# Norming all rows of a mixture of experts under its last expert, and the last expert's own rows apart

## What was changed

The last iteration of the experts' loop is written out, so that the last expert has code of its own. The tile of the copy and constant experts that stood behind each expert moves one place forward, so that none is left behind the last. When the adds of the last expert but one have landed, all sums are loaded, and they are measured, normed and stored while the last expert is still being worked. A norm's root is taken for 8 tiles at a time instead of 4, and 3 of each 8 tiles are normed by GpSimd instead of ScalarE. The last expert's answers no longer go through `sums`: the rows of its own tokens are gathered from `sums` by 4 indirect DMAs, GpSimd adds the weighted bias to them, VectorE adds the weighted product, and the 4 tiles are measured and normed in SBUF. After all 8 blocks of the output are stored, 4 indirect DMAs scatter them over their rows of the output.

```diff
+    LAST = MLPS - 1
+    ALL_ADDS = 16 * (LAST * (ST + 1) + 1)
+    PAIRS = BLOCKS // 2
+    PAIR = 2 * TPK
+    POOLS = (3, 6, 7)
+    rows, bias = x[:, 0], plain[:, 0]
+    sums = tokens.x3
...
-        with eng.Fori(1, MLPS // 2) as e:
+        with eng.Fori(1, MLPS // 2 - 1) as e:
             for i in range(2):
                 body(e, i)
+        for i in range(2):
+            body(MLPS // 2 - 1, i)
...
+    def is_last(s, i):
+        return isinstance(s, int) and s * 2 + i == LAST
+    def act_tile(t):
+        return t % PAIR not in POOLS
+    def pair(n):
+        return slice(n * PAIR, (n + 1) * PAIR)
...
-        sp.wait_ge(sent, 16 * MLPS * (ST + 1))
+        sp.wait_ge(sent, ALL_ADDS)
         for n in range(BLOCKS):
             tokens.load_sums(sp, d, n)
+        for n in range(BLOCKS):
+            sp.wait_ge(act_normed, sum(act_tile(t) for t in range((n + 1) * TPK)))
+            sp.wait_ge(pool_normed, sum(not act_tile(t) for t in range((n + 1) * TPK)))
+            out = d["out"][n * BLK:(n + 1) * BLK, :].rearrange("(p t) c -> p t c", p=P)
+            sp.dma_start(out, sums[:, n * TPK:(n + 1) * TPK]).then_inc(out_done, 16)
+        sp.wait_ge(out_done, 16 * BLOCKS)
...
-        scale(MLPS - 1, (MLPS - 1) % 2)
+        act.wait_ge(sent, ALL_ADDS)
+        for t in range(ST):
+            act.activation(bias[:, t, 0:DIM], b2[:, LAST % 2], ACT.Copy, scale=coef[:, LAST % 2, t:t + 1])\
+               .then_inc(bias_scaled, 1)
+        act.wait_ge(eps_set, 1)
+        for n in range(PAIRS):
+            act.wait_ge(aggr, (n + 1) * PAIR)
+            act.activation(std[:, pair(n)], moments[:, pair(n), 1], ACT.Sqrt, bias=eps[:, 0:1]).then_inc(std_done, 1)
+            act.wait_ge(rstd_done, n + 1)
+            for t in range(n * PAIR, (n + 1) * PAIR):
+                if act_tile(t):
+                    act.activation(sums[:, t], sums[:, t], ACT.Identity, bias=shift[:, t:t + 1], scale=rstd[:, t:t + 1])\
+                       .then_inc(act_normed, 1)
+        act.wait_ge(last_aggr, ST)
+        act.activation(last_std[:], last_moments[:, :, 1], ACT.Sqrt, bias=eps[:, 0:1]).then_inc(last_std_done, 1)
+        act.wait_ge(last_rstd_done, 1)
+        for t in range(ST):
+            act.activation(y[:, LAST % 2, t], y[:, LAST % 2, t], ACT.Identity, bias=last_shift[:, t:t + 1],
+                           scale=last_rstd[:, t:t + 1]).then_inc(last_normed, 1)
...
-        for n in range(MLPS):
+        for n in range(LAST):
             i = n % 2
             if n > 0:
-                pool.wait_ge(sent, 16 * n * (ST + 1))
-                add_plain(n)
                 pool.wait_ge(sent, 16 * (n * (ST + 1) + 1))
+                add_plain(n + 1)
+                pool.wait_ge(sent, 16 * (n * (ST + 1) + 2))
             pool.wait_ge(to_ready, n + 1)
             for t in range(ST):
                 pool.wait_ge(y_scaled, n * ST + t + 1)
                 pool.sem_inc(pool_seen, 1)
                 add(y[:, i, t], to[:, i, t:t + 1])
-            pool.wait_ge(sent, 16 * ((n + 1) * (ST + 1) - (n == 0)))
+            pool.wait_ge(sent, 16 * (n + 1) * (ST + 1) + (16 if n > 0 else -16))
             pool.sem_inc(y_free, 1)
             if n == 0:
-                add_plain(0)
+                for part in range(2):
+                    add_plain(part)
+        pool.wait_ge(to_ready, LAST + 1)
+        for t in range(ST):
+            pool.indirect_dma_start(out=rows[:, t, 0:DIM], out_offset=None, in_=d["sums1"][0:TOKENS, :],
+                                    in_offset=bass.IndirectOffsetOnAxis(ap=to[:, LAST % 2, t:t + 1].bitcast(U32), axis=0),
+                                    bounds_check=TOKENS - 1, oob_is_err=False).then_inc(gathered, 16)
+        pool.wait_ge(gathered, 16 * ST)
+        for t in range(ST):
+            pool.wait_ge(bias_scaled, t + 1)
+            pool.tensor_tensor(rows[:, t, 0:DIM], rows[:, t, 0:DIM], bias[:, t, 0:DIM], ALU.add).then_inc(based, 1)
+        for n in range(PAIRS):
+            pool.wait_ge(rstd_done, n + 1)
+            for t in range(n * PAIR, (n + 1) * PAIR):
+                if not act_tile(t):
+                    pool.tensor_scalar(sums[:, t], sums[:, t], rstd[:, t:t + 1], shift[:, t:t + 1], ALU.mult, ALU.add)\
+                        .then_inc(pool_normed, 1)
+        pool.wait_ge(out_done, 16 * BLOCKS)
+        for t in range(ST):
+            pool.wait_ge(last_normed, t + 1)
+            pool.sem_inc(pool_seen, 1)
+            pool.indirect_dma_start(out=d["out"], out_offset=bass.IndirectOffsetOnAxis(
+                ap=to[:, LAST % 2, t:t + 1].bitcast(U32), axis=0), in_=y[:, LAST % 2, t], in_offset=None,
+                bounds_check=TOKENS - 1, oob_is_err=False).then_inc(last_out, 16)
+        pool.wait_ge(last_out, 16 * ST)
...
+        def measure(t):
+            if t % TPK == 0:
+                dve.wait_ge(tokens.sums_in[t // TPK], 16)
+            dve.bn_stats(stats[:, t], sums[:, t]).then_inc(stat, 1)
+        def summarize(n):
+            for t in range(n * TPK, (n + 1) * TPK):
+                dve.wait_ge(stat, t + 1)
+                dve.bn_aggr(moments[:, t], stats[:, t]).then_inc(aggr, 1)
+        def scale(n):
+            dve.wait_ge(std_done, n + 1)
+            dve.reciprocal(rstd[:, pair(n)], std[:, pair(n)]).then_inc(rstd_step, 1)
+            dve.wait_ge(rstd_step, n + 1)
+            dve.scalar_tensor_tensor(out=shift[:, pair(n)], in0=moments[:, pair(n), 0], scalar=-1.0,
+                                     in1=rstd[:, pair(n)], op0=ALU.mult, op1=ALU.mult).then_inc(rstd_done, 1)
+        def block_of_sums(n):
+            for t in range(n * TPK, (n + 1) * TPK):
+                measure(t)
+            summarize(n)
+        def last_sums(t):
+            i = LAST % 2
+            if t == 0:
+                dve.wait_ge(y_free, LAST + 1)
+            dve.wait_ge(based, t + 1)
+            dve.wait_ge(y_ready, LAST * ST + t + 1)
+            dve.scalar_tensor_tensor(out=y[:, i, t], in0=PY[t % 2][:], scalar=coef[:, i, t:t + 1], in1=rows[:, t, 0:DIM],
+                                     op0=ALU.mult, op1=ALU.add).then_inc(y_done, 1)
+        def last_norm():
+            for t in range(ST):
+                dve.wait_ge(y_done, LAST * ST + t + 1)
+                dve.bn_stats(last_stats[:, t], y[:, LAST % 2, t]).then_inc(last_stat, 1)
+            for t in range(ST):
+                dve.wait_ge(last_stat, t + 1)
+                dve.bn_aggr(last_moments[:, t], last_stats[:, t]).then_inc(last_aggr, 1)
+            dve.wait_ge(last_std_done, 1)
+            dve.reciprocal(last_rstd[:], last_std[:]).then_inc(last_rstd_step, 1)
+            dve.wait_ge(last_rstd_step, 1)
+            dve.scalar_tensor_tensor(out=last_shift[:], in0=last_moments[:, :, 0], scalar=-1.0, in1=last_rstd[:],
+                                     op0=ALU.mult, op1=ALU.mult).then_inc(last_rstd_done, 1)
+        def add_bias(n, i, t):
...
-                    sums(n - 1, 1 - i, t)
+                    add_bias(n - 1, 1 - i, t)
...
+                if is_last(s, i) and f in (FC - 3, FC - 2):
+                    for t in range(2):
+                        measure((f - FC + 3) * 2 + t)
...
+        dve.memset(eps[:], LN_EPS).then_inc(eps_set, 1)
         over_experts(dve, body, plain_destinations)
-        for t in range(ST):
-            sums(MLPS - 1, (MLPS - 1) % 2, t)
...
+        summarize(0)
+        block_of_sums(1)
+        last_sums(0)
+        scale(0)
+        block_of_sums(2)
+        last_sums(1)
+        block_of_sums(3)
+        scale(1)
+        block_of_sums(4)
+        last_sums(2)
+        block_of_sums(5)
+        last_sums(3)
+        scale(2)
+        block_of_sums(6)
+        block_of_sums(7)
+        scale(3)
+        last_norm()
```

More of the change, by code:

```diff
@@ L2153, in experts @@
     w1_high, w1_low = (over.sb(f"w1_{half}", [P, CD, FFN], F32R) for half in ("high", "low"))
+    eps = over.sb("eps", [P, 1])
+    stats, last_stats = over.sb("stats", [P, TILES, 6]), over.sb("last_stats", [P, ST, 6])
+    moments, last_moments = over.sb("moments", [P, TILES, 2]), over.sb("last_moments", [P, ST, 2])
+    std, rstd, shift = (over.sb(n, [P, TILES]) for n in ("std", "rstd", "shift"))
+    last_std, last_rstd, last_shift = (over.sb("last_" + n, [P, ST]) for n in ("std", "rstd", "shift"))
+    LAST = MLPS - 1
[5 more added lines that the diff above has]
+    sums = tokens.x3
     x_in = [a.sem(f"x_in{i}") for i in range(2)]
@@ L2157, in experts @@
                            "h_cut", "h_left", "y_ready", "y_done"))
+    eps_set, gathered, bias_scaled, based, stat, aggr, std_done, rstd_step, rstd_done, act_normed, pool_normed, out_done = (
+        a.sem(n) for n in ("eps_set", "gathered", "bias_scaled", "based", "stat", "aggr", "std_done", "rstd_step", "rstd_done",
+                           "act_normed", "pool_normed", "out_done"))
+    last_stat, last_aggr, last_std_done, last_rstd_step, last_rstd_done, last_normed, last_out = (
```

(21 more changed lines are left out.)

## The computation

```python
h = jnp.einsum('ech,efh->ecf', dm, fc1_weight) + fc1_bias[:, None, :]
h = jax.nn.gelu(h, approximate=False)
out_mlp = jnp.einsum('ecf,ehf->ech', h, fc2_weight) + fc2_bias[:, None, :]
expert_out = jnp.concatenate([out_zero, out_copy, out_const, out_mlp], axis=0)
gathered = expert_out[e_flat, slot]
w = g_flat * keep.astype(g_flat.dtype)
combined = (gathered * w[:, None]).reshape(N, TOP_K, Hd).sum(axis=1)
gate_sums = w.reshape(N, TOP_K).sum(axis=1, keepdims=True)
out = combined / jnp.where(gate_sums > 0, gate_sums, 1.0)
...
x = _layernorm(x + _L1_ffn_ref(x, ...), axis=-1)
```

## Where the time went without the edit

| | |
|---|---|
| median of 3 runs | 1937.18 us (1932.23 to 1944.54) |
| profiled execution | 1937.26 us, span 1935.5 us |
| mean granted TensorE clock | 0.951 |
| PE busy | 1803.4 us (93%) |
| DVE busy | 1428.7 us (74%) |
| ACT busy | 1123.6 us (58%) |
| POOL busy | 516.7 us (27%) |

### One profiled run, no edit

One profiled execution on the slowest core, in us unless ns is written; L12 is line 12 of the kernel. 1 busy time (PEld: TensorE's weight loads), 2 busy tenths in 40 slices (PEclk: granted clock), 3 DMA queues, 4 the chain that ended last, 5 costly groups with the idle time before them and its releaser, 6 DMA issues. The chain is left out here.

```text
span 1935.5 us, 34744 instructions
## 1 busy us (share of the span) xinstructions
PE 1803.4 (93%) x12658; PEld 1174.7 (61%) x12658; DVE 1428.7 (74%) x2812; ACT 1123.6 (58%) x2228; POOL 516.7 (27%) x662
## 2 busy tenths in 40 slices
PE   8979999999999999799999979999999968999992
PEld 4545444444444444488888855555565557999992
DVE  7869999999999999276777555566576454666663
ACT  4634888888888888523322215455454523555554
POOL 5750000333000001132232112113424253444441
PEclk9976999999999999899999969999999888999996
DMA  4883844564435402113454265545555333556645
GB/s 167 288 247 44 128 77 95 132 145 120 79 60 81 81 21 78 46 48 109 138 172 138 77 212 126 135 107 145 139 149 138 112 120 111 147 151 154 151 87 185
DMA packets 146933, 238.98 MB, mean 123 GB/s; under 512 B 25690, under 2 KB 81531, under 8 KB 146785
## 3 DMA queue, kind: packets, MB, share of 16 engines
q1 hardware_dynamic: 113456, 171.48, 36.1%
q0 software_dynamic: 17216, 34.10, 7.0%
q10 hardware_dynamic: 16112, 31.46, 4.6%
HBM read 136.97 MB, written 96.60 MB: 121 GB/s over the span
## 5 line engine op out<-in xcount | busy, mean ns | idle before, releaser
L989 DVE TENSOR_REDUCE b_mx<-b_PM 128x1 f32<-128x512 f32 x1024 | 621.1, 688 | 22.1 <-PE b_PM L843 21.8
L965 ACT ACTIVATE b_probs<-b_PS 128x512 f32<-128x512 f32 x1000 | 524.1, 607 | 68.8 <-PE b_PS L897 53.7
L843 PE MATMUL b_PM<-b_kst,b_qst 48*128 48x512 f32 x888 | 281.2, 431 | 0.0
L2835 ACT ACTIVATE d_probs<-d_PS 128x512 f32<-128x512 f32 (+3 forms) x384 | 166.8, 497 | 188.0 <-PE d_PS L2738 176.5
L897 PE MATMUL b_PS<-b_qst,b_kst 50*128 50x512 f32 x744 | 256.8, 436 | 1.8
L2875 DVE TENSOR_REDUCE d_mx<-d_PM 128x2 f32<-128x1024 f32 (+1 forms) x192 | 180.1, 951 | 103.4 <-PE d_PM L2690 55.6
L897 PEld LDWEIGHTS b_PS<-b_qst,b_kst 50*128 50x128 f32 x744 | 120.4, 184 | 163.3 <-ACT b_probs L965 147.1
L2790 POOL TENSOR_SCALAR_AFFINE_SELECT d_probs<-d_probs 128x128 f32<-128x128 f32 x256 | 74.1, 303 | 273.9 <-ACT d_probs L2835 269.1
L869 PE MATMUL b_PO<-b_probs,x_v 128*32 128x384 f32 (+2 forms) x2048 | 145.2, 390 | 0.0
L843 PEld LDWEIGHTS b_PM<-b_kst,b_qst 48*128 48x128 f32 x888 | 141.9, 184 | 5.1
L869 PE MATMUL b_PO<-b_probs,b_vst 128*32 128x384 f32 (+3 forms) x1960 | 143.0, 397 | 1.0 <-ACT b_probs L965 0.9
(11 more groups left out here) (304 smaller groups left out, 3751.1 us busy)
## 6 DMA issues: line engine op xcount, KB each, us to landing
halves<-a_parts SPq DMA_DIRECT2D x7, 2048.0 KB, 8.7
qk<-c_halves ACTq DMA_DIRECT2D x7, 2048.0 KB
w_w<-L_ffn_fc1T SPq DMA_DIRECT2D x12, 1024.0 KB, 4.9
w_w<-L_ffn_fc2T SPq DMA_DIRECT2D x12, 1024.0 KB, 6.4
b_qst<-halves SPq DMA_DIRECT2D x72, 128.0 KB, 4.4
b_kst<-halves SPq DMA_DIRECT2D x72, 128.0 KB, 7.6
d_qst<-qk SPq DMA_DIRECT2D x36, 256.0 KB, 5.1
d_kst<-qk SPq DMA_DIRECT2D x36, 256.0 KB, 7.2
```

The source lines that it names most:

```text
L843: mm = pe.matmul(PM[n % MBANKS][:], qst[buf][at, p, first:first + P], kst[buf][at, p, kh * BLK:(kh + 1) * BLK], start=True, stop=True)
L965: act.activation(probs[:, s % RING], score_bank(g, s)[:], ACT.Exp).then_inc(exped, 1)
L989: dve.tensor_reduce(mx[:, half, (r * PAIRS0 + p) * TPH + t, kh:kh + 1], PM[n % MBANKS][:], AX.X, ALU.max)\
L2835: act.activation(probs[:, s % RING, 0:w], PS[bank(s)][:, 0:w], ACT.Exp).then_inc(exped, 1)
```

## On the chip

Change in run time: -0.37%.

| | before | after |
|---|---|---|
| median of 20 runs each | 1937.24 us | 1930.74 us |
| lowest to highest | 1932.23 to 1948.85 us | 1923.17 to 1938.87 us |
| profiled execution, its span | 1937.26, 1935.5 us | 1923.17, 1921.5 us |
| mean granted TensorE clock | 0.951 | 0.957 |

The ratio is 0.9963 with a 95% interval of 0.995 to 0.9976: 6.5 us less by the medians, 4.6 to 9.7 us by the interval.

The account below looks back on a forecast made before the run. Experts bound by TensorE before 1900 us, unchanged; behind them a 35 us serial tail. The earlier norm, less stores and scatters coming in, ends at 1927.5 against 1935.5, plus 1 us for gathers: gain 7 us, time 1930 us, range 1923 to 1937.

Parts of the forecast that it names:

- loads of the sums issued: Near the end: adds of the last expert but one landed by about 1883.5 us, where GpSimd was released.
- gathers landed: GpSimd's four gather issues of about 1.85 us from 1883.7, plus 3.7 us from last issue to landing: 1893 us.
- VectorE takes the last expert's first tile: After the gathers and the added bias, VectorE takes this tile near 1894.5 us.
- last scale of the blocks: VectorE's six blocks (10.2 us), three more tiles (1.3) and roots' round trips (about 2) end at about 1908 us.
- ScalarE's last norm of a block ends: ScalarE's five tiles of the last eight take 2.5 us behind the last scale: 1910.5 us.
- last store landed: Stores of the last two blocks, 1 MB together, given 5 us behind the norms: 1915.5 us.
- last scatter landed: Only after the stores: four issues of 1.85 us with 3.7 us behind the last issue's start: 1925 us.
- end: End of the program, after closing: 1927.5 us against 1935.5 before, without the 1 us added for gathers sharing DMA engines.
- the allowance: 1 us added because the gathers share the DMA engines with 4 MB of loads.
- the way to a slower kernel that the forecast named as the strongest: Gathers land 5 us late behind loads, holding VectorE and TensorE; stores take 5 us more: about 1938 to 1940 us.
- The closing: Program's end behind the scatters: 2.5 us, what is left of the 6.2 us after a store.

## Looking back

### Why the prediction was right

The prediction was 1930 us, with 1923 to 1937 us, and 0.93 for a change within 1%; the measured time is 1930.74 us, a ratio of 0.9963. The main cause of the outcome: the norm of all rows was laid under the last expert's products, which ends it 17.5 us earlier (22.4 us instead of 39.9 us behind the last expert's last half), and what came in behind it took 11.8 us of that back (18.0 us from the last norm of a block to the end, instead of 6.2). 5.6 us stay at the end of the profiled executions, and 6.5 us by the medians. With VectorE measuring the blocks behind the last expert again, and all else as changed, the kernel took 1938.70 us against 1935.93 for the kernel before: without that overlap no gain is left. With only the loop's last iteration written out and the tiles of the copy and constant experts moved ahead, the time stayed (ratio 0.9994, 0.9977 to 1.0012), and from the first perceptron expert's first subtraction to the last half the traces show 265.0 us before and 264.8 after, so about 0.3 us were won ahead of the end. The profiled spans differ by 14.0 us, but 8.1 of them arose ahead of the perceptron experts, in code that the change leaves alone. 0.6 us of the 5.6 do not come from the overlap: the changed kernel clears one group of semaphores less at the end (3.1 us from the first clearing to the end, instead of 3.7).

The steps, each counted from the start of VectorE's last half for the last expert:

| step | forecast | measured |
|---|---|---|
| loads of the sums issued | -5.9 us | -6.1 us |
| gathers landed | 3.6 us | 5.1 us |
| VectorE takes the last expert's first tile | 5.1 us | 5.9 us |
| last scale of the blocks | 18.6 us | 19.8 us |
| ScalarE's last norm of a block ends | 21.1 us | 22.4 us |
| last store landed | 26.1 us | 25.4 us |
| last scatter landed | 35.6 us | 32.4 us |
| end | 38.1 us, 39.1 with the allowance | 40.5 us |

1. The sums would be loaded earlier, and VectorE would set the pace up to the last scale. Right within 1.3 us. The late part is the gathers: they are issued faster than the kernel before adds its tiles (1.3 to 1.7 us instead of 1.85), but they land a median of 6.0 us after their issue, where an add landed after 3.74. They run while 4 MB of loads occupy the DMA engines. That the loads are the cause was not tried. VectorE, in order, stood 3.4 us for them, and TensorE 2.0 us behind it; without the gathers the last scale came 2.6 us earlier. This is the way to a slower kernel that the forecast named as the strongest, gathers that queue behind the loads and land 5 us late. The wait came, but the gathers were only 1.5 us late, and the stores took less than given instead of 5 us more.
2. The stores were given 5 us and took 2.94. The scatters behind them were given 9.3 us (four issues of 1.85 and the landing) and took 7.0. The way was right, with issues every 1.3 us and about 2.1 us from the last issue's start at 1911.30 to GpSimd's going on at 1913.42. The Trainium skill, page "DMA: Bandwidth & Descriptors", section "Anatomy of one DMA — SWDGE (gpsimd) path", gives a DMA from GpSimd about 2.0 us plus its bytes at 436 GB/s; for a tile of 128 KB that is an estimate of 2.3 us, near the trace's 2.1 us. The four gathers, of 128 KB too, landed 5.9 to 7.0 us after their issue beside the loads, far above it.
3. The closing was given 2.5 us and took 8.1. This is the step that failed. It was sized as what is left of the 6.2 us behind the last norm before, less a landing of 3.7 us. But that store had landed after about 2.2 us, and the barriers and clearing of semaphores took 4.0 us (3.4 in the changed kernel). And the forecast did not see that the engine with the last work changes: GpSimd's DRAIN, an instruction at the end of the block behind which all engines meet, takes 4.43 us, and in the kernel before it had ended 20 us ahead of the barrier. In the changed kernel no engine computes and no DMA engine moves a byte from 1913.5 to 1918.0 us. With the scatters left out the kernel still stood still for 6.4 us behind its last store, and took 1923.24 us against 1935.58.

So the sum came out near by luck, since two misses of opposite sign nearly cancelled: stores and scatters were oversized by 4.4 us together (2.1 and 2.3), closing undersized by 5.6 us. The end came 1.4 us later behind the last half than forecast with the allowance (40.5 against 39.1 us). The time was nearer (1930.74 against 1930 us), since the medians lie 6.5 us apart and the ends 5.6. The allowance of 1 us for the gathers beside the loads was near their measured lateness of 0.8 us at VectorE.

Two parts of the price can be told apart further. The gate that holds the scatters until all stores have landed costs 1.9 us: with the scatters sent to a tensor of their own, without the gate, the tail was 38.6 instead of 40.5 us. The sharing of the norm with GpSimd is worth 2.6 us: with all tiles on ScalarE the tail was 43.1 us, and the kernel took 1933.28 us against 1935.93 for the kernel before. Each of these tails is from one execution.

### What to carry to other kernels

When work is moved off a serial tail, sum up the new tail to the last instruction, with the engine that ends it by name: here 17.5 us moved away and 11.8 us came back as stores, a gate, scatters and a drain. An engine whose end was hidden can bring a price with it when it becomes the last one; read its closing instructions in the trace before giving it the last transfer. And compare ends from an event that both kernels share, since two spans here differed by 8.1 us that had arisen ahead of all that the change touches.

### What the runs showed of the hardware

- GpSimd's DRAIN at the end of the program's last block took 4.43 or 6.39 us in all eight traces, the longer one also where its DMA queue had been idle for 20.8 us. The ones with 128 indirect DMAs in the program had 4.43, those with 124 had 6.39; the reason stays open. At the end of an earlier block, at 768 us and ahead of every indirect DMA, it took 2.65 us, though GpSimd's last computing there ended as it began. The DRAINs of TensorE, VectorE and ScalarE at the last block's end were over within 0.1 us of their engine's last work (ScalarE's 2.1 us in the changed kernel, under its last four norms).
- A GpSimd row of an indirect DMA ends well before its data is there: the last scatter's row ends at 1912.28, its last packet at 1913.06, and GpSimd goes on at 1913.42. The Trainium skill, page "Perfetto Trace Analysis", section "DMA Instruction — SWDGE (GPSIMD)", says that the shown end is that of writing the descriptors; the trace agrees.
- ScalarE's change to the root's table, which stood hidden in the kernel before (1.28 us at 1900.58, when ScalarE was idle), is hidden in the changed kernel behind VectorE's wait for the gathers; without them VectorE waited 1.34 us for that first root.
